# Edge router: a third buffer of gathered source rows, the general path's gathers one chunk later, and a histogram on two digits of 64 values

**Profiler page.** How to read it: one execution, slowest core, us unless ns; L and a number is a source line. 1 busy time by engine, 2 the same in 40 slices (tenths; PEclk the granted TensorE clock), 3 DMA queues, 4 the chain that set the end, 5 groups by cost and what they waited for, 6 DMA issues and landing times. The chain is left out here.

```text
span 899.7 us, 12066 instructions
## 1 busy us (share of the span) xinstructions
PE 573.7 (64%) x4179; PEld 341.4 (38%) x4179; DVE 582.3 (65%) x1272; ACT 267.7 (30%) x485; POOL 337.4 (37%) x387
## 2 busy tenths in 40 slices
PE   5427779666789764154665346561875774588886
PEld 4314446344566454022222122210874552422332
DVE  7976999999995675587556264637443336555663
ACT  1133223122224331033323031321015343365553
POOL 5023123122334222667774677750003210224344
PEclk9996555556689755565555655555556995579998
DMA  6100000000000003212121111100000000000001
GB/s 175 27 1 1 1 1 1 1 0 2 1 1 1 3 1 50 39 21 37 23 37 32 9 32 29 23 7 0 1 0 1 1 1 1 0 1 0 13 13 24
DMA packets 29161, 13.74 MB, mean 15 GB/s; under 512 B 22353, under 2 KB 26290, under 8 KB 28851
## 3 DMA queue, kind: packets, MB, share of 16 engines
q1 hardware_dynamic: 23858, 11.35, 5.0%
q0 software_dynamic: 5248, 1.68, 2.6%
HBM read 11.46 MB, written 1.55 MB: 14 GB/s over the span
## 5 line engine op out<-in xcount | busy, mean ns | idle before, releaser
L1423 POOL DMA_INDIRECT edge_src_row<-src_rows_dram,slot_src_index x160 | 173.5, 1084 | 57.4 <-issue 48.0
L600 POOL TENSOR_TENSOR wa_scores<-wa_scores,wa_max 128x512 f32<-128x512 f32 x32 | 37.1, 1160 | 160.9 <-DVE wa_max L781 160.9
L491 POOL TENSOR_TENSOR ln_xs<-xn,ln_stats 128x256 f32<-128x256 f32 x32 | 21.2, 672 | 153.5 <-DVE ln_stats L459 94.3
L645 PE MATMUL wa_s_ps<-wa_kbd,wa_qk 64*64 64x512 f32 x128 | 54.9, 945 | 27.4 <-issue 27.4
L544 PE MATMUL ln_pT<-ident,ln_xs 128*64 128x128 f32 (+1 forms) x112 | 27.7, 410 | 49.2 <-POOL ln_xs L491 48.5
L1537 PE MATMUL moe_h_ps<-xT,moe_w 65*128 65x512 f32 x64 | 57.0, 1041 | 0.0
L2016 POOL TENSOR_TENSOR moe_acc<-moe_acc,moe_weighted 128x512 f32<-128x512 f32 x28 | 37.8, 1349 | 47.4 <-DVE moe_weighted L1957 47.3
L1265 DVE TENSOR_TENSOR edge_e<-edge_src_row,edge_dst_row 128x40 f32<-128x40 f32 x16 | 3.2, 200 | 76.3 <-DMA edge_src_row<-src_rows_dram,slot_src_index 76.2
L1957 DVE SCALAR_TENSOR_TENSOR moe_weighted<-moe_y_ps,moe_b_cols,moe_G 128x512 f32<-128x512 f32 x32 | 24.0, 751 | 42.9 <-ACT moe_G L1930 40.7
L738 ACT ACTIVATE wa_probsT<-wa_t_ps 128x512 f32<-128x512 f32 x32 | 19.1, 597 | 105.9 <-PE wa_t_ps L653 105.9
L113 DVE TENSOR_TENSOR edge_scratch<-edge_scratch,last_dst_lo 128x3072 bf16<-128x3072 bf16 x28 | 49.0, 1751 | 0.0
(11 more groups left out here) (377 smaller groups left out, 1425.1 us busy)
## 6 DMA issues: line engine op xcount, KB each, us to landing
edge_onehot_T<-slot_lo_dram SPq DMA_DIRECT2D x16, 320.0 KB, 3.5
edge_src_row<-src_rows_dram,slot_src_index POOLq DMA_INDIRECT x160, 2.5
edge_scratch<-in_L_ffn_edge_index SPq DMA_DIRECT2D x2, 1024.0 KB, 6.1
xrow<-in_x SPq DMA_DIRECT2D x4, 256.0 KB, 7.9
out_h<-h SPq DMA_DIRECT2D x4, 256.0 KB, 2.6
moe_w<-in_L_ffn_W SPq DMA_DIRECT2D x3, 256.0 KB
src_rows_dram<-src_rows SPq DMA_DIRECT2D x1, 320.0 KB
moe_w<-in_L_ffn_W SPq DMA_DIRECT2D x2, 128.0 KB
```

Source lines behind the costliest of these rows:

```text
L600: pool.tensor_tensor(sc[b][:], sc[b][:], bc(mx[b][:], WIN), ALU.subtract).then_inc(shifted, 1)
L645: ins = pe.matmul(s_ps[b][half], qk[b][half, 0, :], kbd[b][half])
L1423: pool.indirect_dma_start(gs[b][:, j, :], None, srow_dram, bass.IndirectOffsetOnAxis(edges.src_index[:, x:x + 1], axis=0))\
```

**Starting point.**

| | us |
|---|---|
| median of three runs (904.64 to 906.4) | 905.33 |
| the profiled execution | 901.5 |
| its span on the core | 899.7 |
| TensorE busy in the span | 573.7 |
| VectorE busy | 582.3 |
| GpSimd busy | 337.4 |
| ScalarE busy | 267.7 |

**Computes.**

```python
h = (x_flat @ W_gat).reshape(M, HEADS, NUM_EXPERTS)
src = jnp.concatenate([edge_index[0], loops])
dst = jnp.concatenate([edge_index[1], loops])
e = jax.nn.leaky_relu(a_src[src] + a_dst[dst], negative_slope=0.2)
e_max = jax.ops.segment_max(e, dst, num_segments=M)
ee = jnp.exp(e - e_max[dst])
denom = jax.ops.segment_sum(ee, dst, num_segments=M)
msg = h[src] * (ee / (denom[dst] + 1e-16))[:, :, None]
agg = jax.ops.segment_sum(msg, dst, num_segments=M)
```

**Modification.** Three things change. The gathered rows get a third buffer: `gs` is now three views into the scratch tile (it reads `edge_scratch` in the rows of after), the wait in front of a gather asks for the chunk three before instead of two, and there is a third semaphore. On GpSimd the general path's loop stands behind `gather(MIDDLE + 1)`; on the other engines it stays behind chunk `MIDDLE`. And the histogram's digits are the upper and the lower 6 bits of the destination, 64 values each, so that both onehots have 24 times 64 columns, and TensorE's small matmuls have 64 rows and 64 columns in two groups. The two groups are added at the end by two matmuls with `fold`; `fold4` and its computation go.

```diff
-        self.after(dve, dve.tensor_scalar(digit, node, 7, None, ALU.arith_shift_right))
+        self.after(dve, dve.tensor_scalar(digit, node, 6, None, ALU.arith_shift_right))
...
-        self.after(dve, dve.tensor_scalar(digit, node, P - 1, None, ALU.bitwise_and))
+        self.after(dve, dve.tensor_scalar(digit, node, D - 1, None, ALU.bitwise_and))
...
-    gs = [loop.sb(f"edge_src_row{b}", [P, RCH, NSRC]) for b in range(2)]
...
-    wide, narrow = P * CCH, TILES * CCH
-    clo = [room[:, b * wide:(b + 1) * wide].rearrange("p (c q x) -> p c q x", c=CCH // 2, x=2) for b in range(2)]
+    wide, half = P * CCH, D * CCH
+    clo = [room[:, b * wide:b * wide + half].rearrange("p (c q x) -> p c q x", c=CCH // 2, x=2) for b in range(2)]
+    chi = [room[:, b * wide + half:(b + 1) * wide].rearrange("p (c q x) -> p c q x", c=CCH // 2, x=2)
+           for b in range(2)]
+    n = RCH * NSRC
+    gs = [room[:, 2 * wide:3 * wide].bitcast(F32)[:, b * n:(b + 1) * n].rearrange("p (c v) -> p c v", c=RCH)
+          for b in range(3)]
...
-                b = c % 2
+                b, src = c % 2, gs[c % 3]
...
-                dve.wait_ge(gathered[b], 16 * RCH * (c // 2 + 1))
-                dve.tensor_tensor(ee[b][:, 0], gs[b][:, :, W:NSRC], ad[b][:, :, 0:GH], ALU.add).then_inc(added, 1)
+                dve.wait_ge(gathered[c % 3], 16 * RCH * (c // 3 + 1))
+                dve.tensor_tensor(ee[b][:, 0], src[:, :, W:NSRC], ad[b][:, :, 0:GH], ALU.add).then_inc(added, 1)
...
-                b = c % 2
-                if c > 1:
-                    pool.wait_ge(weighted, c - 1)
+                b = c % 3
+                if c > 2:
+                    pool.wait_ge(weighted, c - 2)
...
-                if c == MIDDLE:
+                if c == MIDDLE + 1:
                     pool.wait_ge(dst_stored, 16)
...
-                    g = j % 4 * TILES
-                    ins = pe.matmul(count_acc[g:g + TILES], chi[q][:, j // 2, :, j % 2], clo[q][:, j // 2, :, j % 2], start=False, stop=False,
+                    g = j % 2 * D
+                    ins = pe.matmul(count_acc[g:g + D], chi[q][:, j // 2, :, j % 2], clo[q][:, j // 2, :, j % 2], start=False, stop=False,
...
-            pe.matmul(count_sum, grouped, k.fold4[:], start=False, stop=False, skip_group_check=True)
+            for x in range(2):
+                pe.matmul(count_sum[x * D:(x + 1) * D], grouped, k.fold[:, x::2], start=False, stop=False,
+                          skip_group_check=True)
```

More of the change, by code:

```diff
@@ L197, in allocate_constants @@
     k.b2_0 = mem.sb("moe0_b2_cols", [P, E0 // 2])
-    k.fold4 = mem.sb("fold_quarters", [P, TILES])
     k.wl1 = mem.sb("attn1_w", [P, 4, D])
@@ L416, in _ @@
             dve.wait_ge(folds, 1)
-            dve.tensor_tensor(k.fold4[:], k.fold[:, 0:TILES], k.fold[:, TILES:D], ALU.add)
             dve.wait_ge(picked, 3)
@@ L1201, in graph_router @@
     room = edges.scratch[:, 0:3 * EC].bitcast(BF16)
-    wide, narrow = P * CCH, TILES * CCH
-    clo = [room[:, b * wide:(b + 1) * wide].rearrange("p (c q x) -> p c q x", c=CCH // 2, x=2) for b in range(2)]
+    wide, half = P * CCH, D * CCH
[5 more added lines that the diff above has]
+          for b in range(3)]
     room = room[:, 3 * wide:]
-    chi = [room[:, b * narrow:(b + 1) * narrow].rearrange("p (c q x) -> p c q x", c=CCH // 2, x=2) for b in range(2)]
-    iota_twice = room[:, 2 * narrow:2 * narrow + 2 * P].rearrange("p (q x) -> p q x", x=2)
+    iota_twice = room[:, 0:2 * P].rearrange("p (q x) -> p q x", x=2)
     lo_row = [loop.sb(f"edge_onehot_T{b}", [P, RCH * P], BF16) for b in range(2)]
@@ L1213, in graph_router @@
     xval = loop.sb("more_values", [P, GX, GH, GE + 1])
-    room = room[:, 3 * narrow:].bitcast(F32)
+    room = room[:, 2 * P:].bitcast(F32)
     xolo = room[:, 0:GX * P].rearrange("p (c q) -> p c q", c=GX)
@@ L1222, in graph_router @@
     HALF = TILES // 2 * NV
-    count_acc, count_sum = acc[:, 0, HALF:HALF + P], acc[:, 1, HALF:HALF + TILES]
-    grouped = left.rearrange("p c v -> p (c v)")[:, 0:P]
+    count_acc, count_sum = acc[:, 0, HALF:HALF + D], acc[:, 1, HALF:HALF + TILES]
+    grouped = left.rearrange("p c v -> p (c v)")[:, 0:D]
     h_ps = [loop.ps(f"moe0_h_ps{b}", [P, 512]) for b in range(2)]
@@ L1234, in graph_router @@
     h_done, gelu_done, y_done, y_saved = (mem.sem("moe0_" + x) for x in ("h_done", "gelu_done", "y_done", "y_saved"))
-    gathered = [mem.sem(f"edge_gathered{b}") for b in range(2)]
+    gathered = [mem.sem(f"edge_gathered{b}") for b in range(3)]
     lo_loaded, lo_matched = [mem.sem(f"edge_lo_loaded{b}") for b in range(2)], mem.sem("edge_lo_matched")
@@ L1271, in chunk @@
                 dve.wait_ge(exp_done, c + 1)
-                dve.tensor_tensor(val[b][:, :, :, 0:GE], gs[b][:, :, 0:W].rearrange("p c (h e) -> p c h e", e=GE),
+                dve.tensor_tensor(val[b][:, :, :, 0:GE], src[:, :, 0:W].rearrange("p c (h e) -> p c h e", e=GE),
                                   bc(val[b][:, :, :, GE], GE), ALU.mult).then_inc(weighted, 1)
```

**Effect.** The kernel now needs 2.6% less time.

The changed kernel took 884.05 us (median; 880.36 to 886.31) beside 905.87 for the kernel before (904.64 to 911.16): a ratio of 0.9744, with a 95% interval of 0.9693 to 0.9796. That is 21.8 us less; 20.9 were forecast. The profiled execution went from 901.5 to 880.4, its span from 899.7 to 878.5.

The account below looks back on a forecast made before the run. GpSimd's steady train of gathering DMAs was taken as the bound. 380.46 + 173.5 + 5.0 + 1.0 + 17.5 put the last DMA at 577.5, 21.2 earlier; less 0.3, 905.33 - 20.9 = 884.4 us, range 880.5 to 890.

Parts of the forecast that it names:

- The bound and the train: GpSimd's steady train of gathering DMAs, 1.248 us each, sets the router's end; VectorE waits for its rows.
- The third buffer: GpSimd's third gather need not wait for chunk 0 and starts at 380.46 in place of 386.44, 6.0 us earlier.
- The general path: GpSimd's 11.7 us wait for the general path's indices goes, as it issues gather 9 there.
- the loop's head: GpSimd loading the number of rounds and entering the general path's loop: 1.0 us, between 0 and 2.0.
- margin: The general path's indices are there 3.5 us before GpSimd gets past gather 9.
- The holds: Time GpSimd's DMAs take beyond 0.944 us, mostly beside VectorE's histogram: 22.0 to 17.5 us, between 9.2 and 21.3.
- The reading behind it: A DMA starting during a VectorE comparison is held until that one instruction ends, then gets in before the next.
- Its argument that GpSimd does not slow the comparisons: VectorE's comparisons beside DMAs vary only from 1.748 to 1.755 us; put against the kernel becoming slower.
- VectorE's lateness: VectorE starts chunk 9 13.5 us after its rows land, waits again in chunk 11; costs nothing at the end.
- The rivals of a lateness that stays or grows: From chunk 9, VectorE stays late to the end, 897.9 us, chance 0.05; or gets later, 914.7 us, chance 0.03.
- The tail: At the very end TensorE's two passes for the count become four, adding 0.3 us, between 0 and 0.8.
- The sum: GpSimd's last DMA starts at 577.5, 21.2 us before 598.66; less 0.3, the gain is 20.9 us.

Follow-up runs that it names:

- e11_pause: Changed kernel with each comparison cut in four of 384 columns, each waiting on a semaphore for the one ahead; 871.92 us, ratio 0.9624 to the kernel before.
- e3_hist: Kernel before with the histogram's new digits alone, two buffers and the general path where it was; 900.73 us, ratio 0.9921.
- e5_later3: Changed kernel with GpSimd's part of the general path behind gather 11, two chunks further; 895.53 us, ratio 0.9854 to the kernel before.
- e0_after: The changed kernel itself run again, nothing altered; 884.15 us, ratio 0.9747 to the kernel before.

**Why the prediction was right, and where it was off.**

**The bound and the train.** Right. The train got 22.6 us shorter and the span 21.2, while VectorE kept 61.1 us of waits.

**The third buffer**, 6.0 forecast: first DMA to the third gather went from 31.67 us to 25.80, so 5.87.

**The general path**, a wait of 11.7 gone and 1.0 for the loop's head: the wait went, and the loop's head cost nothing. The general path's DMA follows after an ordinary 0.30, and from above the bound of 2.0 was far off. The indices were ready at 489.61 and needed at 492.18: 2.6 us of margin where 3.5 were forecast, which is why the faster train of e11_pause finds them late.

**The holds**, 22.0 to 17.5 forecast, a drop of 4.5: by their rows they went from 21.73 to 16.66, a drop of 5.07. The steps by which this was worked out came out as put: comparisons of 0.95 us, two long DMAs in an ordinary gather of 1.53 and 1.43 to 1.44, gathers 13.6 to 13.8 apart. The reading behind it, release at the end of one comparison, holds for every DMA in the kernels before and after, and fails for shorter comparisons in a row, where a DMA can be held through many of them, and with pauses, where most are not held at all. That the change's comparisons were long enough for it was not known when it was forecast: to that extent the forecast was lucky. Its argument that GpSimd does not slow the comparisons (1.748 to 1.755 us) also holds at that size only. Had the change quartered the comparisons, the same reasoning would have been wrong by more than 35 us (forecast 9 to 11 below the changed kernel's train, measured 28 above it).

The Trainium skill, "SBUF — State Buffer", section "Who interferes with whom", says, marked as inferred, that tensor_tensor does not stall a DMA of GpSimd. e3_hist and e11_pause speak against it here: their excess is 16.44 beside 21.73 before, and 2.72 beside 16.66 in the changed kernel, and in e11_pause only the size and the pauses of VectorE's tensor_tensor differ, with TensorE's waits for them. The same section's rule that a VectorE instruction with two inputs in SBUF contends with a GpSimd instruction that reads SBUF fits, as the DMA takes its indices from there; that this read is what is held was not tried. The prediction weighed the first of the two sentences alone.

**VectorE's lateness**, 13.5 us in chunk 9 and gone by chunk 11: chunk 9's last DMA is at 490.94, its rows are there 3.2 later by the landing of the earlier trace rows, and VectorE starts on them at 506.71, 12.6 late; chunk 11 waits 4.61. The rivals of a lateness that stays or grows fall with that. e5_later3 shows what a longer lateness costs: there VectorE starts chunk 9 some 25 us later in the train than in the changed kernel, GpSimd has to wait for it, and the train is 10.6 longer.

**The tail**, +0.3: from the last DMA to the copy of the count it took 11.34 us before and 11.24 after, so -0.1. The four passes of TensorE, two by two, were busy for 0.37 us together, where the two of before took 0.64.

**The sum.** The terms were too cautious: the train gained 22.6 where 21.2 were worked out. The profiled execution came out near the forecast since its first gather started 1.66 us later than in the profile before. That start lay between 354.4 and 359.0 in all the profiles, and has nothing to do with the change. So an error of 0.3 us in the span is partly luck; the terms themselves were off by up to 1.0. The median's 0.35 us from the forecast is luck too: it scatters by more than that from one set of runs to the next (884.05, 884.15 and 882.27 for the changed kernel).

**What to carry to other kernels.**

Where GpSimd's indirect DMAs set the pace, look for what lengthens single ones, and lay them beside VectorE's rows: the engine with room to spare can be the one that slows the one without. Shortening what holds them helps only as long as they get in between; a run of short instructions without a pause held them longer than one long instruction did, and a semaphore wait between the instructions, on an engine that waits anyway, took 15.7 us a gather down to 12.65. A general rule read from instructions of one size should be tried at another size before it is built on.

**What the runs showed of the hardware that was not expected.**

- A DMA of GpSimd gets in at the end of the comparison that it met with 1536 columns or more (246 of 246), and mostly not with 384 (4 of 18). With a pause of some 0.04 us between those of 384, 53 of 59 were not held at all. Why the long comparisons let it in without a pause stays open, and so does why the four that got in among sixteen short ones had all met one of the first three.
- A comparison can be the one that yields: in e11_pause one that met the start of a DMA took up to 0.432 us, where 0.358 is the median.
- Behind the last DMA lie stages that the change doesn't touch, and they took 300.8 to 308.9 us in these profiles: 300.8 and 306.5 for two executions of the changed kernel. The windows view of 30 us of image attention, 90 us behind the last DMA, of the changed kernel and then of e0_after (columns as in the earlier trace rows: busy us and number of instructions of TensorE, its weight loads, VectorE, ScalarE and GpSimd, then the granted clock, the DMA engines' busy share and GB/s):

```profile
668.00:698.00 30.00, 23.57 (x249) 17.38 (x248) 9.77 (x22) 11.69 (x20) 4.65 (x8) 0.86 0.00 1
```

```profile
667.00:697.00 30.00, 23.33 (x212) 17.41 (x213) 8.11 (x19) 10.09 (x17) 4.65 (x8) 0.72 0.01 1
```

TensorE is busy alike, but got through 249 matmuls at a granted clock of 0.86 and 212 at 0.72, both between its two levels of 1.2 and 2.4 GHz. The work ahead is the same in both; why it was granted less there was not looked into. Scatter of this size is why parts of a few microseconds were read from the train.
